# Reordering Pool's sum, scatters and norm roots in a token pipeline

### What is the reference?

```python
t = _to_tokens(x)                                  # (4, 4096, 256)
t = t + _L1_attn_ref(_ln_t(t), ...)                # windowed attention, 8 heads, windows of 64
t = t + _L1_ffn_ref(_ln_t(t), ...)                 # mixture of experts
...
def _moe(tokens, router_w, w1, b1, w2, b2):
    logits = tokens.astype(jnp.float32) @ router_w.astype(jnp.float32).T
    probs = jax.nn.softmax(logits, axis=-1)
    rw, re = jax.lax.top_k(probs, TOP_K)           # TOP_K = 2
    rw = rw / jnp.maximum(rw.sum(-1, keepdims=True), 1e-12)
    combine = jnp.zeros((N, E), tokens.dtype).at[jnp.arange(N)[:, None], re].set(rw)
    out = tokens
    for e in range(E):
        h = jax.nn.gelu(tokens @ w1[e] + b1[e], approximate=False)
        y = h @ w2[e] + b2[e]
        out = out + combine[:, e:e + 1] * y
    return out
```

### Which lines change?

In a step that opens no image, Pool issues the eight scatters before the sum; in every step, the first norm's root stands directly behind the second norm's, ahead of both. `add_bo` gets a wait for the sum of the chunk whose buffer it overwrites.

```diff
             def add_bo(j, par):
                 pool.wait_ge(n1_ready, j + 1)
+                at_least(pool, first_ready, j - 1)
                 for u in range(SUBS):
                     last = pool.tensor_tensor(res[:, par, u, :], xt[:, u, :], bo[:, :], ALU.add)
                 last.then_inc(bo_added, 1)
...
                 if att:
                     inverse_root(1, i)
+                    if has_input(i):
+                        inverse_root(0, i + 2)
+                    if not new_image:
+                        scatter(i - 1, 1 - par)
                     pool.wait_ge(n2_ready, i + 1)
                     at_least(pool, first_out, i * 16)
                     pool.tensor_tensor(first[:, :], res[:, par, :, :].rearrange("p u c -> p (u c)"),
                                        tok[:, par, :, :].rearrange("p u c -> p (u c)"), ALU.add)\
                         .then_inc(first_ready, 1)
-                    if has_input(i):
-                        inverse_root(0, i + 2)
-                    if not new_image:
-                        scatter(i - 1, 1 - par)
```

### Where does the old version spend its time?

How to read it: one execution, slowest core, us unless ns; L and a number is a source line. 1 busy time by engine, 2 the same in 40 slices (tenths; PEclk the granted TensorE clock), 3 DMA queues, 4 the chain that set the end, 5 groups by cost and what they waited for, 6 DMA issues and landing times.

```text
span 3871.6 us, 70737 instructions
## 1 busy us (share of the span) xinstructions
PE 3260.6 (84%) x21394; PEld 2535.3 (65%) x21394; DVE 2936.8 (76%) x7338; ACT 1734.7 (45%) x3521; POOL 1985.8 (51%) x1974
## 2 busy tenths in 40 slices
PE   5899989998999888885777699998899989986772
PEld 2667667776777666663555577777677767775651
DVE  2988998999898999984777767776788878863223
ACT  2555545555565555552322244444444444542331
POOL 2666666666666677752344423332544554444226
PEclk9999999999999999997878799998999989998995
DMA  6999999999999999983111144444555566566775
GB/s 225 401 410 411 392 390 411 411 401 383 402 411 409 403 401 403 403 337 107 50 59 59 56 142 148 142 148 125 159 182 169 155 185 190 164 187 192 233 216 179
DMA packets 454653, 992.02 MB, mean 256 GB/s; under 512 B 76340, under 2 KB 253940, under 8 KB 453128
## 3 DMA queue, kind: packets, MB, share of 16 engines
q0 software_dynamic: 192000, 675.39, 45.2%
q1 hardware_dynamic: 262280, 312.11, 25.4%
HBM read 825.79 MB, written 161.52 MB: 255 GB/s over the span
## 4 chain that ended last, share of the span: by engine, by line
PE 23%; DVE 13%; issue 5%; ACT 4%; POOL 4%; SPq 3%; DMA 2%; ACTq 0%; DVEq 0%; POOLq 0%
PE ph L1724 4%; PE py L1733 3%; PE fa L1776 3%; PE ga L1893 2%; DVE prob L1557 2%; PE ga L1786 2%; PE ga L1707 2%; PE pf L1924 2%; PE ga L1880 2%; DVE ln_stats L1480 1%; POOL got L1185 1%; POOL slots L1144 1%; DVE prob L1550 1%; DVE top L1549 1%; DVE total L1555 1%
## 5 line engine op out<-in xcount | busy, mean ns | idle before, releaser
L351 POOL DMA_INDIRECT rows<-table,idx_all x1152 | 1100.9, 956 | 597.3 <-DVE mixed_sb L523 349.6
L684 PE MATMUL ps_conv<-sampled,weights 128*128 128x256 f32 x4608 | 1094.6, 381 | 0.0
L523 DVE SCALAR_TENSOR_TENSOR ps_acc<-rows,wts_all,ps_acc 128x256 f32<-128x256 f32 x2304 | 956.4, 483 | 137.0 <-ACT ps_acc L379 112.3
L684 PEld LDWEIGHTS ps_conv<-sampled,weights 128*128 128x128 f32 x4608 | 834.3, 191 | 90.4
L379 ACT ACTIVATE ps_acc<-rows,wts_all 128x256 f32<-128x256 f32 x1152 | 534.8, 476 | 616.1 <-DMA rows<-table,idx_all 447.9
L523 DVE SCALAR_TENSOR_TENSOR mixed_sb<-rows,wts_all,ps_acc 128x256 f32<-128x256 f32 x1152 | 499.0, 475 | 0.0
L671 PE MATMUL ps_turn<-ident,mixed_sb 128*128 128x128 f32 x2304 | 370.1, 283 | 152.3 <-DVE mixed_sb L523 147.8
L671 PEld LDWEIGHTS ps_turn<-ident,mixed_sb 128*128 128x128 f32 x2304 | 253.9, 141 | 342.8 <-DVE mixed_sb L523 295.3
L1156 POOL TENSOR_TENSOR ln_rs<-ln_var,c_power 128x4 f32<-128x4 f32 x64 | 65.8, 1028 | 684.1 <-DVE ln_var L1486 684.1
L1185 POOL DMA_INDIRECT got<-results,cidx x256 | 257.0, 1004 | 270.0 <-DVE acc L1670 175.4
L1733 PE MATMUL py<-w,hid_t 128*128 x1152 | 322.2, 404 | 83.9 <-DVE ys L1369 64.7
(11 more groups left out here) (187 smaller groups left out, 4481.1 us busy)
## 6 DMA issues: line engine op xcount, KB each, us to landing
w<-in_w SPq DMA_DIRECT2D x288, 256.0 KB, 3.3
xs<-slots SPq DMA_DIRECT2D x288, 128.0 KB, 2.4
results<-ys SPq DMA_DIRECT2D x288, 128.0 KB
table<-tok SPq DMA_DIRECT2D x68, 512.0 KB, 8.6
rows<-table,idx_all POOLq DMA_INDIRECT x1152, 11.8
raw<-in_x SPq DMA_DIRECT2D x8, 2048.0 KB, 11.2
conv_raw<-conv_sb SPq DMA_DIRECT2D x32, 512.0 KB, 7.9
firsts<-first SPq DMA_DIRECT2D x32, 512.0 KB
```

The lines of the kernel that those rows point to most:

```text
L351: pool.indirect_dma_start(rows[:, g % RING, :], None, tables[b], bass.IndirectOffsetOnAxis(idx_all[:, par, r, j, q, t:t + 1], 0))\
L523: ins = dve.scalar_tensor_tensor(mixed_sb[:, g % (2 * MIX), :] if corner == CORNERS - 1 else ps_acc[:, g % (2 * ACCS), :], rows[:, g % RIN ...
L684: last = pe.matmul(ps_conv[:, s % 2, m, :], weights[:, t, h, m * P:(m + 1) * P], sampled[:, pair % FILES, h, :], start=(t == 0 and h == 0 ...
```

### How long did it take before?

| what | before |
|---|---|
| median time of 3 runs | 3878.98 us |
| profiled execution, its time / its span | 3873.93 us / 3871.6 us |
| busy share PE / DVE / ACT / POOL | 84% / 76% / 45% / 51% |
| mean granted TensorE clock | 0.931 |
| Pool's sum `first`, L1200 | 75.2 us, 32 times, mean 2.351 us |
| Pool's addition `add_x`, L1137 | 75.4 us, 32 times, mean 2.358 us |
| VectorE's softmax product, L1557 | 127.0 us, 64 times, mean 1.984 us, median 1.226 us |
| VectorE's placement addition, L1389 | 55.1 us, 32 times, mean 1.721 us, shortest 0.184 us |
| Pool's idle time until VectorE's variances, ahead of L1156 | 684.1 us |

### Did it help?

Change in run time: +1.5%.

The changed kernel took 3940.8 us (median of 4 runs, 3939.35 to 3943.7), beside 3881.1 us for the kernel before in the same runs: a ratio of 1.0154, 95% interval 1.0136 to 1.0172. It is slower by about 60 us; 3862 us was forecast. The profiled execution has a span of 3941.6 us, against 3871.6 us.

What follows compares the result with a forecast made beforehand. A 50-step pipeline bound by a chain from TensorE over VectorE and ScalarE and back, Pool having idle time. Late steps -19, middle +5, attention-only nearly even, root -3: -17 us, so 3862 us, range 3848 to 3884.

Steps and rivals of the forecast that it cites:

- the step that failed: Softmax's second product on VectorE: held by Pool's moved sum alone, slipping in ahead of add_x, ending near 16.6 instead of 18.3.
- Attention-only steps: Steps with attention only: the sum's and add_x's effects on the softmax's product nearly cancel; no size given.
- Middle steps: Product ready at 16.1, behind add_x's start, ending near 18.9 instead of 18.35: +0.6 us in 8 steps, +5.
- Late steps: Attention, experts and combine together: product held by the sum alone, 1.7 us saved in about 11 steps, -19 us.
- The root ahead of the sum: First norm's root, no longer behind the sum, gives about 1 us in each of three image-opening steps: -3 us.
- the scatters started 1.75 us sooner: Pool's scatters behind the placements: start about 1.75 us sooner, as the placement addition no longer lasts 1.94 us.
- The later gathers: Later gathers and store of the sum should fit in existing slack; no cost counted.
- The other side that the forecast named: VectorE kept out between sum and add_x: late steps lose 0.7 us each, about 3891 us; slower overall given 0.10.

### Why was the prediction wrong?

**The main cause, and the step that failed.** The kernel became 60 us slower mainly because Pool's sum now stands where VectorE's softmax instructions become ready, directly ahead of another 128x1024 addition, and the two together hold such an instruction. The forecast had the softmax's product wait for the moved sum alone and slip in ahead of the next large Pool addition, the residual addition for a later chunk, as a small placement addition had slipped in between the sum and a root. It didn't: in the changed kernel sum and residual addition stand back to back on Pool, and the product was held through both, 4.77 us in a late step where about 2.2 were forecast, 1.23 are its undisturbed time and 3.89 stood before. Over the token stage, the product and the softmax's subtraction grew by 51.1 us. That this pair is the cause in the middle and late steps is shown by three kernels that keep the sum behind the placements and part it from the residual addition: with the residual addition moved later in the step the kernel took 3885.5 us instead of 3940.8, with the sum behind the second of the eight scatters 3853.6 us, and with a mere 128x4 instruction between the two 3918.4 us, where the product lasted 2.48 us in a late step. Six middle steps took 302.55 and 306.69 us with the first two, instead of 326.77; with the third they stayed at 323.22, as the residual addition and what follows it on Pool then held the next subtraction (3.89 us).

**The evidence used for that step was of another case.** That VectorE got in between sum and root was true, but a root is a 128x4 instruction. The profile of the kernel before held a nearer case: in a late step the product was ready at 3057.72 us, while the last scatter issued, and the residual addition, which started 0.44 us later, went first, so that the product took 3.89 us. With an instruction of the root's size put behind the sum VectorE got in again and the small instruction waited (2.04 us). A second 128x1024 addition, standing ready, kept it out in every step where the two stand back to back. Size alone doesn't decide it: in the same kernel with the small instruction, three 128x256 additions behind the residual addition passed a waiting product too (3.71 us). What decides it isn't settled by these runs.

**Attention-only steps: forecast nearly even, lost 3.0 us each** (280.74 to 298.52 us for six). The forecast named the product alone. There the pair meets the subtraction one exponential earlier, at 6.00 us instead of 1.23, while the product is freed (2.94 to 1.23): +3.06 us. Parting the pair doesn't mend these steps: they took 304.62 us with the residual addition moved later and 307.85 with the small instruction, as the sum still held the subtraction (3.64 us) and later Pool additions then the product. With the sum behind the second scatter, where it meets neither, they took 283.62. So here the cost is the sum's place behind the last scatter, with the pair or without it.

**Middle steps: forecast +0.6 us each, measured +2.7** (310.44 to 326.77 for six). The direction was right by luck, as the mechanism was another: the forecast had the product ready behind the residual addition's start, held by that alone for about 2.8 us. In most of these steps it was ready about 1.6 us sooner, 1.0 to 1.3 us into the sum, and was held by both for 4.51 to 4.79 us. It came sooner because TensorE's matmuls behind the second norm ran at the higher clock level, where most middle steps of the kernel before had the lower one (1.09 us instead of 1.97 for one group). Later in the step it was the reverse: behind the longer wait three groups ran at the lower level, 5.81 us instead of 3.20. In the one followed row by row the wait is +2.30 us and the clock +1.04 net; the forecast had no term for the clock.

**Late steps: forecast -1.7 us each, measured +1.1 and +2.9** (five steps 269.58 to 275.28, four steps 204.78 to 216.53). The wait costs about the same in both; the difference goes with the clock. In the five steps, matmuls behind the second exponential had run at the lower level in the kernel before as well (1.88 to 2.05 us for the first group, 2.05 after). In the four steps of the last image they had not: 1.13 us before, 2.04 or 2.05 after, behind waits of 2.22 to 2.26 us instead of about 1.50. There the product ended only 0.74 us later behind the second norm, so most of the 2.9 us lies behind it; the granted clock fell from 1.00 to 0.94, and PE's busy time grew by 10.2 us over the four steps. That the longer wait brought the lower clock is argued, not shown: no run changed the clock by itself, and in the five late steps of the kernel before it had fallen behind 1.49 or 1.50 us too.

**The root ahead of the sum: forecast -3 us, measured nothing.** With the roots' move alone the kernel took 3878.5 us, a ratio of 0.9998 (0.9984 to 1.0012).

**What held.** The placement addition fell from 1.94 to 0.18 us and the scatters started 1.75 us sooner (2.48 us behind the addition's start for 4.23), and in the late steps this brought the product forward by only about 0.15 us (15.75 us behind the second norm's output for 15.89): the placements are off the chain there. The later gathers cost nothing that shows: VectorE's waits for them were 31.4 us before and 29.4 after. The other side that the forecast named, VectorE kept out by two back-to-back additions, is what happened, but at 3891 us it was sized without the subtraction in the attention-only steps and without the clock.

The Trainium skill, "SBUF — State Buffer", section "Who interferes with whom", states that a VectorE instruction with two SBUF inputs contends with a GpSimd instruction that reads SBUF; its section "Summary: rules for kernel authors" says that the second to issue fully blocks until the first finishes. The trace agrees on who contends: product, subtraction and placement addition are stretched, while the reductions stayed at 1.220 us before and after. On how long, the measurement differs and decides: a product that issued during the sum waited for the sum and for the addition that started behind it (4.77 us).

### What carries over to other kernels?

Before moving work on Pool, write down which VectorE instructions with two SBUF inputs are ready while it runs, and what large Pool instruction will then stand next to it: two 2.35 us additions in a row held such an instruction for both, and removing a stall off the chain (0.18 instead of 1.94 us) paid nothing against it. Before counting on VectorE to slip in between, look in the profile at hand for a case of the same sizes and order. The gap to look for is one where VectorE reads PSUM or reduces; here it was behind the second scatter, where VectorE's mask additions took 0.69 us beside the sum, as elsewhere, and it gained 0.7% beside the kernel before. And price a longer wait of a chain with TensorE in it by the matmuls behind it too, from rows at either clock level.

### What did the runs show of the hardware that was not expected?

- VectorE, waiting since the sum, was passed over by a second 128x1024 Pool addition (4.77 us) but not by a 128x4 one (2.48 us, the small one waiting instead). Ahead of four 128x256 additions it went both ways: in the kernel before, a product ready 0.56 us into the residual addition got in before the first of them (2.94 us); with the 128x4 instruction added, one ready 1.77 us into it got in only before the fourth (3.71 us).
- The wait works in the other direction as well: in a late step of the changed kernel the sixth of the eight scatter issues took 1.37 us instead of 0.96 beside the running subtraction, and the seventh of an attention-only step of the kernel before took 1.94 us:

```profile
1991.59 1.23 DVE L1550 TENSOR_TENSOR prob<-prob,top 128x1024 f32<-128x1024 f32 x1
1991.70 1.94 POOL L1144 DMA_INDIRECT slots<-ctok,scat_idx  x1 [0.30 <-issue]
```

- TensorE's clock did not follow the one wait alone: ahead of a matmul group of 1.13 us it had waited 1.50 us for the subtraction in a late step of the kernel before, at 3291.96 us, while in another, at 3011.75 us, a group of 2.04 us stood behind a wait of 1.49. Behind the 2.27 us of the changed kernel it took 2.05. What else decides it stays open.
